# First query tile of each head: ScalarE rectifies the scores and subtracts the maximum, VectorE's shift of that tile is dropped

**Trace summary.** The page is one execution under the profiler, slowest core; times in us unless marked ns, Lnnn a source line. Parts: engine busy times, 40 slices in busy tenths (PEclk is TensorE's granted clock), DMA queues, the critical chain, the costliest instruction groups (busy, mean ns, idle before and its releaser), DMA issues. The chain is left out here.

```text
span 1695.5 us, 36682 instructions
## 1 busy us (share of the span) xinstructions
PE 1353.1 (80%) x9782; PEld 897.9 (53%) x9783; DVE 1319.7 (78%) x4457; ACT 746.6 (44%) x1720; POOL 552.2 (33%) x540
## 2 busy tenths in 40 slices
PE   3999969999999999999999737888888937766400
PEld 1566636666666666666666425566555624444200
DVE  5677749999999999999999754888888734434278
ACT  0344425556555655565555402333333325555300
POOL 4455410000000000000000034555556535777756
PEclk8999979999999999999999958898999868899855
DMA  8965453334333343333333267333333123333286
GB/s 257 235 196 182 145 164 94 90 90 118 99 89 90 93 123 89 90 93 99 88 91 93 63 153 202 125 116 110 107 108 118 37 87 95 107 101 101 70 240 205
DMA packets 166037, 205.85 MB, mean 121 GB/s; under 512 B 22224, under 2 KB 125872, under 8 KB 165872
## 3 DMA queue, kind: packets, MB, share of 16 engines
q1 hardware_dynamic: 116048, 147.31, 32.2%
q10 hardware_dynamic: 38384, 36.53, 7.0%
q0 software_dynamic: 11568, 21.58, 4.4%
HBM read 129.17 MB, written 81.18 MB: 124 GB/s over the span
## 5 line engine op out<-in xcount | busy, mean ns | idle before, releaser
L778 ACT ACTIVATE att_prob<-att_t 128x512 f32<-128x512 f32 (+3 forms) x1024 | 401.5, 438 | 317.2 <-PE att_t L709 313.6
L647 DVE CUSTOM_DVE_ANT_0 att_scaled<-att_s,att_table 128x512 f32<-128x512 f32 (+3 forms) x1024 | 477.6, 501 | 16.7 <-PE att_s L693 16.7
L706 PE MATMUL att_t<-ident,att_shifted 128*128 128x128 f32 x2560 | 419.3, 278 | 15.2 <-DVE att_shifted L658 14.6
L658 DVE TENSOR_SCALAR att_shifted<-att_scaled,att_top 128x512 f32<-128x512 f32 (+3 forms) x1024 | 368.5, 398 | 0.0
L706 PEld LDWEIGHTS att_t<-ident,att_shifted 128*128 128x128 f32 x2560 | 296.8, 141 | 77.3 <-issue 34.4
L693 PE MATMUL att_s<-att_K,att_Q 96*128 96x512 bf16 (+3 forms) x1024 | 247.8, 304 | 14.5 <-DMA att_K<-k_d 14.5
L620 POOL COPY att_V<-V_all 128x256 f32 (+1 forms) x64 | 25.6, 401 | 698.5 <-PE att_o L722 698.5
L709 PE MATMUL att_t<-att_future,att_identb 128*128 128x128 bf16 x1024 | 224.2, 219 | 0.0
L722 PE MATMUL att_o<-att_prob,att_V 128*32 128x512 f32 (+3 forms) x2048 | 190.3, 444 | 1.3 <-ACT att_ctxT L756 1.3
L1444 POOL DMA_INDIRECT routed_d<-exp_y,exp_ids x156 | 153.4, 983 | 71.7 <-issue 42.1
L1020 POOL DMA_INDIRECT region_d<-feed_rows,feed_place x128 | 124.5, 973 | 151.8 <-ACT feed_rows L1331 120.0
(11 more groups left out here) (157 smaller groups left out, 1883.4 us busy)
## 6 DMA issues: line engine op xcount, KB each, us to landing
ctx_d<-att_ctxT ACTq DMA_DIRECT2D x64, 256.0 KB, 2.0
q_d<-proj_part SPq DMA_DIRECT2D x32, 384.0 KB, 2.5
k_d<-proj_part SPq DMA_DIRECT2D x32, 384.0 KB, 2.6
att_Q<-q_d SPq DMA_DIRECT2D x64, 192.0 KB, 3.0
att_K<-k_d SPq DMA_DIRECT2D x64, 192.0 KB, 3.5
exp_rows<-region_d ACTq DMA_DIRECT2D x39, 258.0 KB, 2.9
x<-in_x SPq DMA_DIRECT2D x16, 512.0 KB, 4.1
att_Q<-q_d SPq DMA_DIRECT2D x64, 128.0 KB, 3.0
```

The source lines that it names most:

```text
L647: last = nc.vector.tensor_tensor_reduce(scaled[:, r, c:c + w], s_ps[r][:, c:c + w], table[:, g, h, N - w:N], 1.0, 0.0, ALU.mult, ALU.max, ...
L658: last = nc.vector.tensor_scalar(shifted[:, r, c:c + w], scaled[:, r, c:c + w], 0.0, top[:, r, i:i + 1], ALU.max, ALU.subtract)
L706: last = nc.tensor.matmul(t_ps[u % 2][:, c:c + P], shifted[:, u % SLOTS, c:c + P], ident[:, :], start=True, stop=c not in diagonal, is_tra ...
L778: nc.scalar.activation(out, src, ACT.Exp).then_inc(exped, 1)
```

**Old kernel.**

- median of 3 runs: 1698.38 us (1697.83 to 1700.84)
- profiled execution: 1697.22 us, span 1695.5 us
- mean granted TensorE clock: 0.917
- TensorE busy: 1353.1 us (80%)
- VectorE busy: 1319.7 us (78%)
- ScalarE busy: 746.6 us (44%)
- GpSimd busy: 552.2 us (33%)

**Task.**

```python
q, k, val = (proj(Wq), proj(Wk), proj(Wv))
R = jnp.abs(pos[:, None] - pos[None, :]).astype(x.dtype)
R_hat = (1.0 + jnp.exp(vv)) / (1.0 + jnp.exp(vv - wv * R))
scores = jax.nn.relu(jnp.einsum('bhqd,bhkd->bhqk', q, k)) * R_hat[None]
causal = jnp.triu(jnp.ones((n, n), dtype=bool), k=1)
scores = jnp.where(causal[None, None], -jnp.inf, scores)
attn = jax.nn.softmax(scores / np.sqrt(hd).astype(x.dtype), axis=-1)
ctx = jnp.einsum('bhqk,bhkd->bhqd', attn, val)
```

**Patch.** For the 128-key tile of each head, ScalarE copies the rectified scores out of PSUM into `pos` (`clip`), VectorE's `maximum` reads `pos` in place of PSUM, and ScalarE writes the maximum minus the scaled score into `shifted` (`ease`); VectorE's `shift` leaves the tile out. The sign is turned around, so its causal mask is positive (`beyond`) and its exponential takes a scale of -1. `maximum(u)` of units 1, 3, 6 and 8 waits for `clip(u)`, and the turn waits for `ease(u)` too. ScalarE runs in order: `clip(u + 3)` stands behind the exponentials of unit u, and `ease(u + 1)` ahead of them.

```diff
@@ -504,6 +504,7 @@
             units += [[(h, 3, 0)], [(h, 0, 0), (h, 2, P)]]
         units += [[(p, 1, 0), (p + 1, 1, 2 * P)]]
     NU = len(units)
+    FIRST = [u for u in range(NU) if units[u][0][1] == 0]
     WHEN = {3: 0, 5: 1, 6: 2, 8: 3}
     LEAD = 4
     SLOTS = 5
@@ -520,9 +521,11 @@
         unit = kit.sb("unit", [P, P], BF16)
         identb = kit.sb("identb", [P, P], BF16)
         future = kit.sb("future", [P, P], BF16)
+        beyond = kit.sb("beyond", [P, P], BF16)
         scaled = kit.sb("scaled", [P, SLOTS, N])
         top = kit.sb("top", [P, SLOTS, 2])
         shifted = kit.sb("shifted", [P, SLOTS, N])
+        pos = kit.sb("pos", [P, 2, P])
 
         prob = kit.sb("prob", [P, 2 * G * SPAN + N])
         ctxT = kit.sb("ctxT", [P, 2, N])
@@ -538,6 +541,8 @@
         scores = kit.sem("scores")
         maxed = kit.sem("maxed")
         relued = kit.sem("relued")
+        clipped = kit.sem("clipped")
+        eased = kit.sem("eased")
         turned = kit.sem("turned")
         exped = kit.sem("exped")
         zeros_set = kit.sem("zeros_set")
@@ -630,6 +635,8 @@
                 pool.wait_ge(zeros_set, 2)
                 nc.gpsimd.affine_select(future[:, :], zeros[:, :], pattern=[[1, P]], compare_op=ALU.is_ge,
                                         fill=HIDDEN, base=0, channel_multiplier=-1).then_inc(future_set, 1)
+                nc.gpsimd.affine_select(beyond[:, :], zeros[:, :], pattern=[[1, P]], compare_op=ALU.is_ge,
+                                        fill=-HIDDEN, base=0, channel_multiplier=-1).then_inc(future_set, 1)
                 nc.gpsimd.affine_select(identb[:, :], unit[:, :], pattern=[[-1, P]], compare_op=ALU.is_equal,
                                         fill=0.0, base=0, channel_multiplier=1).then_inc(future_set, 1)
                 values(0, 0)
@@ -640,10 +647,21 @@
             @block_.vector
             def _(dve):
                 def maximum(n, u, g):
-                    hold(dve, scores, n * NU + (u + 1))
+                    if u in FIRST:
+
+                        hold(dve, clipped, n * len(FIRST) + (FIRST.index(u) + 1))
+                    else:
+                        hold(dve, scores, n * NU + (u + 1))
                     for i, (h, t, c) in enumerate(units[u]):
                         w = (t + 1) * P
                         r = u % SLOTS
+                        if t == 0:
+
+                            f = FIRST.index(u)
+                            last = nc.vector.tensor_tensor_reduce(
+                                scaled[:, r, c:c + w], pos[:, f % 2, :], table[:, g, h, N - w:N], 1.0, 0.0,
+                                ALU.mult, ALU.max, top[:, r, i:i + 1])
+                            continue
                         last = nc.vector.tensor_tensor_reduce(
                             scaled[:, r, c:c + w], s_ps[r][:, c:c + w], table[:, g, h, N - w:N], 1.0, 0.0,
                             ALU.mult, ALU.max, top[:, r, i:i + 1])
@@ -695,6 +715,9 @@
                     last.then_inc(scores, 1)
 
                 def turn(n, s, u):
+                    if u in FIRST:
+
+                        hold(pe, eased, n * len(FIRST) + (FIRST.index(u) + 1))
                     pe.wait_ge(relued, n * NU + (u + 1))
                     if u >= 2:
 
@@ -706,7 +729,7 @@
                         last = nc.tensor.matmul(t_ps[u % 2][:, c:c + P], shifted[:, u % SLOTS, c:c + P], ident[:, :],
                                                 start=True, stop=c not in diagonal, is_transpose=True)
                         if c in diagonal:
-                            last = nc.tensor.matmul(t_ps[u % 2][:, c:c + P], identb[:, :], future[:, :],
+                            last = nc.tensor.matmul(t_ps[u % 2][:, c:c + P], identb[:, :], (beyond if u in FIRST and c == 0 else future)[:, :],
                                                     start=False, stop=True)
                     last.then_inc(turned, 1)
 
@@ -735,7 +758,7 @@
                             context_of(n - 1, 1 - s, WHEN[u])
 
                 pe.wait_ge(ones_set, 1)
-                pe.wait_ge(future_set, 2)
+                pe.wait_ge(future_set, 3)
                 for u in range(LEAD):
                     score(0, 0, u)
                 step(0, 0, prev=False)
@@ -760,8 +783,27 @@
                     act.dma_start(dram["ctx"][n % B, n // B].rearrange("h r n -> (h r) n"), ctxT[:, s, :]
                                   ).then_inc(stored[s], 16)
 
-                def step(n, s, prev=True, before=True):
+                def clip(n, u):
+
+                    f = FIRST.index(u)
+                    hold(act, scores, n * NU + (u + 1))
+                    if f >= 2:
+                        act.wait_ge(maxed, n * NU + (FIRST[f - 2] + 1))
+                    elif not isinstance(n, int) or n:
+                        act.wait_ge(maxed, (n - 1) * NU + (FIRST[f + 2] + 1))
+                    nc.scalar.activation(pos[:, f % 2, :], s_ps[u % SLOTS][:, 0:P], ACT.Relu).then_inc(clipped, 1)
+
+                def ease(n, u):
+
+                    act.wait_ge(maxed, n * NU + (u + 1))
+                    r = u % SLOTS
+                    nc.scalar.activation(shifted[:, r, 0:P], scaled[:, r, 0:P], ACT.Identity, bias=top[:, r, 0:1],
+                                         scale=-1.0).then_inc(eased, 1)
+
+                def step(n, s, prev=True, before=True, following=True):
                     for u in range(NU):
+                        if u + 1 in FIRST:
+                            ease(n, u + 1)
                         act.wait_ge(turned, n * NU + (u + 1))
                         if u == 0 and (not isinstance(n, int) or n >= 2):
 
@@ -775,15 +817,24 @@
                             src = t_ps[u % 2][:, c:c + w]
                             if t:
                                 src = src.rearrange("p (j n) -> p j n", n=P)
-                            nc.scalar.activation(out, src, ACT.Exp).then_inc(exped, 1)
+                            nc.scalar.activation(out, src, ACT.Exp, scale=1.0 if t else -1.0).then_inc(exped, 1)
+                        if u + 3 in FIRST:
+                            clip(n, u + 3)
+                        elif u + 3 - NU in FIRST and following:
+                            clip(n + 1, u + 3 - NU)
                         if u == 1 and before:
                             store(n - 2, s)
                     if prev:
                         copy(n - 1, 1 - s)
 
+                for u in FIRST:
+                    if u < 3:
+                        clip(0, u)
                 step(0, 0, prev=False, before=False)
                 step(1, 1, before=False)
-                pairs(act, 2, STEPS, step)
+                pairs(act, 2, STEPS - 2, step)
+                step(STEPS - 2, 0)
+                step(STEPS - 1, 1, following=False)
                 copy(STEPS - 1, 1)
                 store(STEPS - 2, 0)
                 store(STEPS - 1, 1)
```

**Effect.** Change in run time: +11.5%.

| | before | after |
|---|---|---|
| median | 1699.61 us (4 runs, 1697.83 to 1703.41) | 1895.22 us (4 runs, 1894.32 to 1896.68) |
| ratio | | 1.1148, 95% interval 1.1127 to 1.1170 |
| span of the profiled execution | 1695.5 us | 1894.0 us |
| first to last per-step copy of the values on GpSimd | 228.1 to 951.8 us | 227.2 to 1141.5 us |

The copy of the values runs once a step, so the last row dates the attention: 723.7 us before, 914.3 us after, which is 190.6 of the 198.5 us by which the span grew. Some work of the attention lies behind the last copy: its last exponential starts at 963.3 us before and at 1156.2 us after. The other stages hardly changed.

The account below looks back on a forecast made before the run. VectorE, never idle in the attention, was taken as the bound, with TensorE 98% busy. Stalls of 3.76 us less 0.76 saved make 3.0 us a step, over 64 steps +192 us: 1890 us, between 1825 and 1950.

Parts of the forecast that it names:

- The loop's length: From VectorE leaving shift(3) to the start of maximum(6): claimed 2.05 us; 1.9 us behind units 0 and 5.
- The stalls: VectorE's waits in the loop, met four times a step: 2 x 0.92 + 2 x 0.96 = 3.76 us.
- The step: One attention step: 3.76 us of stalls less 0.76 saved, 14.3 us in place of 11.3.
- The 0.19 us that a dropped shift saves: On VectorE, a 128-key shift lasts 0.300 us, about 0.11 of it overlapping its successor, so 0.19 us each.
- The clock and TensorE's queues: On TensorE, queues between turns or a lower clock as it idles more would add to the time; no size given.
- the idle time that was to hold ScalarE's work: On ScalarE, 83 us free of 200 was to hold eight more instructions a step of about 0.28 us.
- the size of the gain without the loop: If clips came in time: some 0.5 us a step as far as TensorE lets it, 1668 us; chance of faster 0.04.
- VectorE's 0.76 us a step: VectorE's work saved in the attention by dropping four 128-key shifts a step, 0.19 us each.

**Why the prediction was right, and what in it was wrong.**

**The main cause.** The change made the kernel 1.115 times as long because ScalarE does the clip of unit u+3 (its rectification of the first tile's scores, for which VectorE's maximum waits) behind the exponentials of unit u. That closes a loop: shift(u) on VectorE, turn(u) on TensorE, exponentials(u) and clip(u+3) on ScalarE, maximum(u+3) on VectorE. It lasts 2.04 or 1.91 us, VectorE has 0.9 to 1.1 us of work to put into it, and it is met four times a step. With the clip as the only part of the change the kernel took 1922 us; with the same instructions and only the clip's place moved (the clip of unit u+4, ahead of unit u's exponentials) it took 1705 us, and VectorE was busy for 600.00 of 600 us.

**The loop's length: forecast 2.05 us, measured 2.04, in part by luck.** In the changed kernel VectorE left shift(3) at 702.56 and began maximum(6) at 704.60. The way to the exponentials was as read from the kernel before, 1.03 us against 1.04. Behind them, the forecast let the clip start when the exponentials end and gave VectorE 0.07 us to take it up. In the trace the clip starts 0.12 us before they end (704.13; they run from 703.59 to 704.25), and VectorE starts 0.19 us after the clip's end at 704.41. The two misses cancel. Behind unit 5 the loop was put at 1.9 us and was 1.91 (705.70 to 707.61). The forecast gave as the reason one exponential of 0.60 us in place of 0.66; of the 0.13 us between the two loops most is elsewhere: the exponential starts 0.95 us after VectorE leaves the shift, not 1.03.

**The stalls: forecast 3.76 us a step.** The trace shows 3.45 us of idle time. To this about 0.09 us of the last instruction's tail comes in each of the four stalls (a shift at 702.23 is 0.42 us long, and its successor starts after 0.33), 3.8 in all.

**The step: forecast 14.3 us, measured 14.36.** The step before was 11.31 us, so this is +3.05 us over 64 steps, and 1890 us forecast against 1895 measured. That what is put into the loop is paid four times a step shows in a second, unused clip that put the real one off by 0.16 us: it made the step 0.68 us longer and the kernel 1943 us, although ScalarE was idle for 39% of the stage.

**The 0.19 us that a dropped shift saves: borne out.** With the clip kept and the first tile's shift given back to VectorE, the step grew by 0.38 us, twice 0.19. Two of the four dropped shifts lie in the stretch from a late maximum to the next loop's start; the other two fall into VectorE's idle time, which shrank from 3.45 to 3.06 us a step.

**The clock and TensorE's queues** were named as what might move the sum. Neither did: the granted clock was 1.00 before and after in the stretch from 500 to 700 us, and the turn started 0.22 us after VectorE left the shift, against 0.24 before.

**What was wrong: the idle time that was to hold ScalarE's work.** The prediction took the eight new ScalarE instructions as 0.28 us each and free in ScalarE's idle time, and said that if the clips came in time, the time would be 1668 us. With the clips moved and the ease (ScalarE's subtraction of the maximum) left where the change puts it, the kernel took 1833 us. With the ease as the only part of the change, and the first tile not rectified, it took 1780 us, where I had expected 1660 to 1680. The ease is 0.41 us long, not 0.28. It stands behind the exponentials of an earlier unit in ScalarE's order, and for two units a step behind a copy or a store too, though its input has been ready for longer, and it holds the next turn of TensorE: 75.0 us of waits in 600. This second loop was hidden in the measured kernel, where the first made TensorE idle anyway. So it didn't touch the forecast of 1890 us. An engine's idle share says that work fits, not that it fits where it stands.

**What was wrong: the size of the gain without the loop.** The 1668 us took 0.5 us a step of gain from a TensorE that was busy for 196.08 of 200 us. A TensorE with 2% to spare can give back only about 0.2 us of an 11.3 us step, 14 us in all, so an estimate from that row is 1684 us. With both parts moved (the ease of unit u+2 and the clip of unit u+4, ahead of unit u's exponentials) the kernel took 1683 us, 0.989 of the time before: TensorE was then busy for all of 600 us, and of VectorE's 0.76 us a step 0.3 showed.

The Trainium skill bears on this in two places. The page "PSUM — Partial Sum Buffer" (Engine vs sequencer instructions) says that the queues of ScalarE and VectorE are strictly first in, first out; the traces agree: with the ease as the only part of the change, the ease of unit 3, whose input had been ready for 2.7 us, started only at 709.10, behind exponentials that ended at 708.99. The page "ScalarE: Activation LUTs" (What ACT_TABLE_LOAD costs) gives 280 ns + 0.833 ns a column for an activation with a bias pointer and 186 ns + 0.833 ns a column with an immediate scale and bias, which for 128 columns makes an estimate of 387 and 293 ns. The traces have 407 ns for the ease and 277 ns for the clip, in the same order but 130 ns apart and not 93. The two also differ in what they read, the clip PSUM and the ease SBUF, so no run here shows how much of the difference is the bias.

**What to carry to other kernels.**

When a part of one engine's work is moved to another, follow the new wait back through the program order of the engine that takes it: if it stands behind something that depends on the waiting engine itself, it closes a loop. The loop's length, read from the trace of before, less the work that the waiting engine can put into it, gives the stall. Idle time on the receiving engine, here 41% of the stage before, is no measure of it. The same instructions placed further ahead in ScalarE's order turned 1.115 into 0.989, but only once both loops were opened; opening the first alone gave 1.078.

**What the runs showed of the hardware.**

A hand-off between engines takes time beyond the instruction that the other engine waits for, and by differing amounts. In the kernel before, VectorE's shift ended at 706.49 and TensorE started 0.13 us later:

```profile
705.85 0.64 DVE L658 TENSOR_SCALAR att_shifted<-att_scaled,att_top 128x128 f32<-128x128 f32 x2
...
706.62 0.32 PE L706 MATMUL att_t<-ident,att_shifted 128*128 128x128 f32 x1 [0.21 <-DVE att_shifted L658]
```

In the changed kernel ScalarE's clip ended at 704.41 and VectorE started 0.19 us later. With the ease as the only part of the change, ScalarE's ease ended at 709.50 and TensorE started 0.37 us later, and the other wait of that step took the same 0.37 us (707.15 to 707.52). How much of the last is the hand-off itself, and how much is the two further waits that TensorE's sequencer has to get through ahead of that turn, was not tried.
